# A four-layer transformer kernel: second feed-forward network split, its last part run a batch behind, PSUM banks regrouped by stream, residuals added by identity matmuls

**Trace summary.** One profiled execution on the slowest core, in us unless ns is written; L12 is line 12 of the kernel. 1 busy time (PEld: TensorE's weight loads), 2 busy tenths in 40 slices (PEclk: granted clock), 3 DMA queues, 4 the chain that ended last, 5 costly groups with the idle time before them and its releaser, 6 DMA issues.

```text
span 924.6 us, 28466 instructions
## 1 busy us (share of the span) xinstructions
PE 711.9 (77%) x12787; PEld 558.5 (60%) x12787; DVE 539.8 (58%) x1057; ACT 331.4 (36%) x489; POOL 111.5 (12%) x139
## 2 busy tenths in 40 slices
PE   2555578998689978988689878987789877975685
PEld 1453456676467756676467656676567755762574
DVE  4255565766469455856477556846576647854331
ACT  1312143434235333534244424623344514520251
POOL 2000000121002100111002100210002101220021
PEclk9857697999899978999799979998799979995788
DMA  6000000000000000000000000000000000000000
GB/s 208 1 13 1 1 3 15 1 1 15 15 2 1 14 4 15 1 1 15 14 2 1 14 4 15 1 2 14 15 2 1 14 4 3 1 5 10 2 1 11
DMA packets 13496, 10.65 MB, mean 12 GB/s; under 512 B 753, under 2 KB 12097, under 8 KB 13377
## 3 DMA queue, kind: packets, MB, share of 16 engines
q1 hardware_dynamic: 13376, 8.74, 3.2%
HBM read 6.64 MB, written 2.10 MB: 9 GB/s over the span
## 4 chain that ended last, share of the span: by engine, by line
issue 41%; DVE 27%; PE 24%; POOL 4%; ACT 3%; SPq 1%; POOLq 0%; DMA 0%; DVEq 0%; ACTq 0%
PE quad L1089 3%; DVE shared L573 3%; PE quad L916 2%; DVE hid_q L576 2%; POOL ln_rs L387 2%; DVE hh_nat L574 2%; PE quad L1082 2%; PE quad L1078 2%; PE quad L1079 2%; DVE rope_c L723 2%; DVE q_amax L565 2%; DVE hh_nat L568 2%; DVE ln_st L613 1%; DVE hid_f L749 1%; DVE q_sc L566 1%
## 5 line engine op out<-in xcount | busy, mean ns | idle before, releaser
L710 DVE TENSOR_REDUCE max_w<-quad 128x16 f32<-128x1536 f32 x32 | 56.2, 1756 | 56.2 <-PE quad L970 56.0
L385 POOL TENSOR_TENSOR ln_ve<-ln_mv,eps 128x4 f32<-128x4 f32 (+1 forms) x40 | 7.9, 197 | 643.2 <-DVE ln_mv L618 643.2
L392 POOL TENSOR_TENSOR hid_f<-shared,hid_f 128x512 fp32r<-128x512 f32 x32 | 44.6, 1394 | 132.9 <-ACT hid_f L507 132.7
L1082 PE MATMUL bank<-hid_f,hh_T 128*128 128x512 f32 x128 | 50.9, 398 | 0.4 <-POOL hid_f L392 0.4
L1078 PE MATMUL quad<-hid_f,hh_T 128*128 128x512 f32 x128 | 51.1, 400 | 0.0
L1078 PE MATMUL bank<-hid_f,hh_T 128*128 128x512 f32 x128 | 50.7, 396 | 0.0
L1079 PE MATMUL bank<-hid_f,hh_T 128*128 128x512 f32 x128 | 50.0, 391 | 0.0
L1082 PE MATMUL quad<-hid_f,hh_T 128*128 128x512 f32 x128 | 49.9, 390 | 0.0
L1079 PE MATMUL quad<-hid_f,hh_T 128*128 128x512 f32 x128 | 49.8, 389 | 0.0
L993 PE MATMUL quad<-qT_w,shared_w 32*128 32x96 f32 (+2 forms) x1024 | 36.9, 289 | 16.1 <-ACT hh_nat L498 14.9
L458 ACT ACTIVATE shared<-bank 32x512 f32<-32x512 f32 x32 | 18.8, 588 | 84.8 <-PE bank L819 84.2
(11 more groups left out here) (220 smaller groups left out, 1789.6 us busy)
## 6 DMA issues: line engine op xcount, KB each, us to landing
x_in<-in_L_attn_X_dram SPq DMA_DIRECT2D x8, 256.0 KB, 2.8
hh_nat<-in_L_ffn_h_w_dram SPq DMA_DIRECT2D x2, 1024.0 KB
out_dram<-x_out SPq DMA_DIRECT2D x8, 256.0 KB, 2.4
shared_w<-in_L_ffn_w_w_dram SPq DMA_DIRECT2D x2, 256.0 KB
cst<-in_consts_dram SPq DMA_DIRECT2D x1, 436.0 KB, 3.6
x<-in_L_ffn_w_w_dram SPq DMA_DIRECT2D x1, 256.0 KB
yT_w<-in_L_attn_w_attn_dram SPq DMA_DIRECT2D x1, 192.0 KB, 2.6
shared_w<-in_L_ffn_w_down_dram SPq DMA_DIRECT2D x1, 176.0 KB, 2.5
```

Of the source, the lines that this page charges most:

```text
L392: nc.gpsimd.tensor_tensor(hid_f[1][:, 1, o, :], h_f[:, o, :], hid_f[1][:, 0, o, :], ALU.subtract).then_inc(g_lo, 1)
L710: dve.tensor_reduce(max_w[:, t, :, :], by_head(quad).rearrange("p r m k n -> p r m (k n)"), AX.X, ALU.max, negate=True).then_inc(v["max"], 1)
L1082: last = pe.matmul(ps, w[:, 0, k, :], x[:, 1, k, :], start=False, stop=(k == NK - 1))
```

**Old kernel.**

| what | value |
|---|---|
| median of 3 runs | 929.98 us (927.47 to 939.68) |
| profiled execution, its own time | 926.77 us |
| its span | 924.6 us |
| TensorE (PE) busy | 711.9 us, 77% |
| VectorE (DVE) busy | 539.8 us, 58% |
| ScalarE (ACT) busy | 331.4 us, 36% |
| GpSimd (POOL) busy | 111.5 us, 12% |
| chain that ended last | issue 41%, DVE 27%, PE 24%, POOL 4%, ACT 3% |

**Reference program.**

```python
x = L0_attn_X                                            # (8, 512, 128) float32
x = layernorm(x + L0_attn(x))    # Y = Q @ cumsum(K^T V), 16 heads of 8, mixed by tril(L) tril(L)^T, then Wc
x = layernorm(x + L0_ffn(x))     # FP4: blocks of 16 scaled, rounded to a grid; silu(gate) * up, 352 wide, down
x = layernorm(x + L1_attn(x))    # rotary q and k, softmax over a window of 64 keys back, w_proj
x = layernorm(x + L1_ffn(x))
def L1_ffn(x):                   # t(x, w, s) = (x @ w.T) * s, w of -1, 0, 1 (scaled here)
    h = silu(t(x, w1, s1)) * t(x, w2, s2)                # 128 -> 512
    h = gelu(t(h, h1, sh1))                              # 512 -> 512
    h = gelu(t(h, h2, sh2))                              # 512 -> 512
    return t(h, w3, s3)                                  # 512 -> 128
```

**Patch.** Stream c is cut: the last two of the four blocks of the second hidden layer, the output projection and the last norm become a stream d, which in each pass of the loop works on batch i - 1. They stand in the first half of the list. The hidden blocks are cut in halves (`part`), and some steps of a as well. Each stream has PSUM banks of its own: a two, c and d two, b four (and for its sums one of a's and one of c's); where a step used to take turns between two pairs of banks it now has one pair. Three residuals are added by a matmul with the identity into the same bank, and the norms then read PSUM; the fourth residual is still added by VectorE. The scale s3 is multiplied into w3 once. Half of the expanded keys is written by ScalarE, from a third transposed copy. ScalarE runs one-column activations ahead of the first Exp, Silu and Gelu. The third block of the quantized hidden layer is moved and multiplied with 96 rows in place of 128. The loop has six passes, with three partial bodies written out around it, in place of seven and one.

```diff
-        TURNA_BANK, TURNQ_BANK, GATE_BANK, UP_BANK, TURNH_BANK, DOWN_BANK = 0, 0, (0, 4), (1, 5), (4, 5, 2, 3), 4
-        TURNW_BANK, QK_BANK, VW_BANK, TURNQK_BANK, TURNM_BANK, SUM_BANK, VA_BANK = 6, (6, 7), 5, (4, 6), 4, (2, 3), 0
-        TURNF_BANK, FFN_BANK, HIDDEN_BANK, OUT_BANK = 2, (6, 7, 3, 2), (0, 1, 6, 7), 5
+        TURNA_BANK, KV_BANK, Q_BANK, K_BANK, SCORE_BANK, STATE_BANK, VA_BANK, Y_BANK, ZA_BANK = (
+            A0, (A1, A0), A1, A0, (A1, A0), (A1, A0), A1, A0, A0)
+        TURNQ_BANK, GATE_BANK, UP_BANK, TURNH_BANK, DOWN_BANK = A0, A0, A1, (A0, A1, A1, A0), A1
+        TURNW_BANK, QK_BANK, VW_BANK, TURNQK_BANK, TURNM_BANK, SUM_BANK = Q0, (Q1, Q2), Q3, (Q0, Q1, Q2), Q0, (A1, C1)
+        TURNF_BANK, FFN_BANK, HIDDEN_BANK, OUT_BANK = C1, (C0, C1), (C0, C1), C0
...
-            ("b_turn",), ("a_turn",), ("b_proj",), ("a_proj",), ("b_values",), ("b_turnqk",), ("a_scores",), ("b_max", 0),
-            ("a_state",), ("b_max", 1), ("a_values",), ("b_max", 2), ("b_max", 3), ("b_split",), ("a_y",), ("b_turnm",), ("a_norm",), ("a_normed",),
-            ("a_quant",), ("b_score", 0), ("b_score", 1), ("b_weigh", 0), ("b_score", 2), ("b_weigh", 1), ("b_out", 0),
-            ("a_turnq",), ("b_norm", 0), ("b_weigh", 2), ("b_normed", 0), ("b_out", 1), ("a_gate", 0), ("a_gate", 1), ("a_up", 0),
-            ("b_norm", 1), ("a_up", 1), ("a_gate", 2), ("a_gate", 3), ("b_normed", 1), ("a_up", 2), ("c_turn",), ("a_up", 3),
-            *[("c_gate", o) for o in range(NK)], ("c_hidden", 1, 0), ("a_quanth", 0), *[("c_hidden", 1, o) for o in range(1, NK)],
-            ("a_turnh", 0), ("a_quanth", 1), ("c_hidden", 2, 0), ("c_hidden", 2, 1), ("a_turnh", 1), ("c_hidden", 2, 2),
-            ("a_down",), ("a_norm2",), ("a_normed2",), ("c_hidden", 2, 3), ("c_out",), ("c_norm",), ("c_normed",),
+            ("a_turn",), ("a_proj", 0), ("d_hidden", 2, 2, 0), ("b_turn",), ("a_proj", 1), ("b_proj",), ("b_values",),
+            ("d_hidden", 2, 2, 1), ("b_turnqk",), ("a_scores", 0), ("a_scores", 1), ("b_max", 0), ("d_hidden", 2, 3, 0),
+            ("a_scores", 2), ("a_scores", 3), ("b_max", 1), ("d_hidden", 2, 3, 1), ("a_state", 0), ("b_max", 2), ("d_out", 0),
+            ("a_state", 1), ("b_max", 3), ("a_values",), ("d_out", 1), ("b_split",), ("d_norm",), ("a_y", 0), ("b_turnm",),
+            ("a_y", 1), ("b_score", 0), ("a_norm",), ("d_normed",), ("a_normed",), ("a_quant",), ("b_score", 1), ("b_weigh", 0),
+            ("b_score", 2), ("b_weigh", 1), ("b_out", 0), ("a_turnq",), ("b_norm", 0), ("b_weigh", 2), ("b_normed", 0), ("b_out", 1),
+            ("a_gate", 0), ("b_norm", 1), ("a_up", 0), ("a_gate", 1), ("a_up", 1), ("b_normed", 1), ("a_gate", 2), ("c_turn",),
+            ("a_up", 2), ("c_gate", 0), ("a_gate", 3), ("a_up", 3), ("c_gate", 1), ("a_quanth", 0, 0), ("c_gate", 2), ("c_gate", 3),
+            ("c_hidden", 1, 0, 0), ("c_hidden", 1, 0, 1), ("a_quanth", 0, 1), ("c_hidden", 1, 1, 0), ("c_hidden", 1, 1, 1),
+            ("c_hidden", 1, 2, 0), ("a_turnh", 0), ("a_quanth", 1, 0), ("c_hidden", 1, 2, 1), ("c_hidden", 1, 3, 0), ("c_hidden", 1, 3, 1),
+            ("a_quanth", 1, 1), ("c_hidden", 2, 0, 0), ("c_hidden", 2, 0, 1), ("a_turnh", 1), ("c_hidden", 2, 1, 0), ("a_down",),
+            ("c_hidden", 2, 1, 1), ("a_norm2",), ("a_normed2",),
...
+        BATCH = {"a": 1, "b": 0, "c": 0, "d": -1}
+
+        def body(steps, i, streams="abcd"):
             for name, *which in ORDER:
-                if name in steps:
-                    steps[name](i + 1 if name[0] == "a" else i, *which)
+                if name in steps and name[0] in streams:
+                    steps[name](i + BATCH[name[0]], *which)
+
+        def all_bodies(eng, steps):
+            body(steps, 0, "abc")
+            with eng.Fori(1, B - 1) as i:
+                body(steps, i)
+            body(steps, B - 1, "bcd")
+            body(steps, B, "d")
...
+                act.wait_ge(p["qkT"], 3 * i + 3)
+                for m in range(M // 2, M):
+                    act.activation(kx_w[:, :, m, :], by_chunk(bank[TURNQK_BANK[2]]), ACT.Copy,
+                                   scale=const("row_head")[:, m:m + 1]).then_inc(a["kxw"], 1)
+
+            def b_split(i):
+                act.activation(act_warm[:, :], ident[:, 0:1], ACT.Exp)
...
-                dst = h_f[:, o, :] if n == 1 else hid2_f[:, o, :]
-                act.activation(dst, bank[HIDDEN_BANK[o]][:, :], ACT.Gelu,
+                dst = h_f[:, o, :] if n == 1 else hid2_f[o]
+                act.activation(dst, bank[HIDDEN_BANK[o % 2]][:, :], ACT.Gelu,
...
-                        dve.tensor_copy(dst, turned(g)).then_inc(w_dve, 1)
+                        if g == W3_TURN:
+                            dve.wait_ge(d_ffn, 16 * LOADS["ffn"])
+                            dve.tensor_tensor(dst, turned(g), s3_row[:, :].unsqueeze(1).to_broadcast([P, NK, P]), ALU.mult).then_inc(w_dve, 1)
+                        else:
+                            dve.tensor_copy(dst, turned(g)).then_inc(w_dve, 1)
...
-                dve.tensor_tensor(ln_r[k][:, tiles, :], z, resid[:, tiles, :], ALU.add).then_inc(l_step[k], 1)
-                dve.wait_ge(l_step[k], at + 1)
-                for t in range(tiles.start, tiles.stop):
-                    last = dve.bn_stats(ln_st[k][:, t, :], ln_r[k][:, t, :])
-                last.then_inc(l_step[k], 1)
+                if resid is not None:
+                    dve.tensor_tensor(ln_r[k][:, tiles, :], z, resid[:, tiles, :], ALU.add).then_inc(l_step[k], 1)
+                    dve.wait_ge(l_step[k], at + 1)
+                    for t in range(tiles.start, tiles.stop):
+                        last = dve.bn_stats(ln_st[k][:, t, :], ln_r[k][:, t, :])
+                    last.then_inc(l_step[k], 1)
+                else:
+                    for t in range(tiles.start, tiles.stop):
+                        last = dve.bn_stats(ln_st[k][:, t, :], z[:, t - tiles.start, :])
+                        if t == tiles.start:
+                            last.then_inc(l_step[k], 1)
...
-                    last = dve.tensor_scalar(dst[:, t, :], ln_r[k][:, t, :], ln_mv[k][:, t, 0:1], ln_rs[k][:, t:t + 1],
+                    last = dve.tensor_scalar(dst[:, t, :], z[:, t - tiles.start, :], ln_mv[k][:, t, 0:1], ln_rs[k][:, t:t + 1],
...
-                norm_sums(j, 0, by_tile(bank[1]), x_in)
+                norm_sums(j, 0, by_tile(bank[ZA_BANK]), None)
...
-            def c_out(i):
+            def d_norm(i):
                 dve.wait_ge(p["zf"], i + 1)
                 dve.wait_ge(d_out, 16 * (i + 1))
-                dve.tensor_tensor(x_out[:, :, :], by_tile(bank[OUT_BANK]), s3_row[:, :].unsqueeze(1).to_broadcast([P, NT, P]),
-                                  ALU.mult).then_inc(v["z3"], 1)
-
-            def c_norm(i):
-                dve.wait_ge(v["z3"], i + 2)
-                norm_sums(i, 3, x_out[:, :, :], x3)
+                norm_sums(i, 3, by_tile(bank[OUT_BANK]), x3)
...
+                    since(pe, l_step[1], 4 * j)
...
-                    last = pe.matmul(bank[1][:, t * P:(t + 1) * P], yT_a[:, t * P:(t + 1) * P], out0_T[:, :],
-                                     start=True, stop=True)
+                    pe.matmul(bank[ZA_BANK][:, t * P:(t + 1) * P], yT_a[:, t * P:(t + 1) * P], out0_T[:, :],
+                              start=True, stop=False)
+                    last = pe.matmul(bank[ZA_BANK][:, t * P:(t + 1) * P], ident, x_in[:, t, :], start=False, stop=True)
...
-                if t >= 2:
-                    pe.wait_ge(v["hid4"], NT * j + t - 1)
+                    since(pe, l_step[2], 8 * j - 4)
+                else:
+                    pe.wait_ge(v["hid4"], NT * j + t)
                 lhs = xqT[:, t * P:(t + 1) * P]
-                pe.matmul(bank[GATE_BANK[t % 2]][:, 0:I4], lhs, gate_T[:, 0:I4], start=True, stop=True)
-                pe.matmul(bank[UP_BANK[t % 2]][:, 0:I4], lhs, up_T[:, 0:I4], start=True, stop=True).then_inc(p["gu"], 1)
+                pe.matmul(bank[GATE_BANK][:, 0:I4], lhs, gate_T[:, 0:I4], start=True, stop=True)
+                pe.matmul(bank[UP_BANK][:, 0:I4], lhs, up_T[:, 0:I4], start=True, stop=True).then_inc(p["gu"], 1)
...
-                if o >= 2:
-                    pe.wait_ge(v["h0"], NK * i + o - 1)
+                    since(pe, l_step[3], 4 * i - 3)
                 w = w12_T[:, :, :, o * P:(o + 1) * P]
                 for k in range(2):
-                    ps = bank[FFN_BANK[(2 * o + k) % 4]][:, :]
+                    ps = bank[FFN_BANK[k]][:, :]
+                    if o > 0:
+                        pe.wait_ge(v["h0"] if k else a["silu_f"], NK * i + o)
+                    elif k == 1:
+                        pe.wait_ge(v["xlo"], i + 1)
...
+                ps = bank[HIDDEN_BANK[o % 2]][:, :]
+                if part == 0:
+                    if n == 1:
+                        pe.wait_ge(a["silu_f"] if o == 0 else v["h0"] if o == 1 else a["gelu1"], NK * i + (NK if o < 2 else o - 1))
```

(111 more changed lines are left out.)

189 lines of the change are left out of this document (90 added, 99 removed).

**Effect.** The kernel now needs 6.3% more time.

The changed kernel takes 987.36 us (median of 5 runs, 982.57 to 999.21) against 929.19 us of the kernel before, a ratio of 1.063 (95% interval 1.058 to 1.068): slower by 58 us.

What follows compares the result with a forecast made beforehand. No engine is full: TensorE's in-order work plus unfilled waits make the period. 6+1.5+1.5-2.2-1.5 = 5.3 us a batch, 37 us over seven loop periods, some 3 more in the last body: 890 us, range 862 to 918.

Steps and rivals of the forecast that it cites:

- moved work absorbed: 24 hidden matmuls and the projection, 9.1 us, move into the maxima's waits; two thirds absorbed: 6 us a batch saved.
- the clock: TensorE, busier in the windowed attention's stretches, should keep its granted clock up: 1.5 us a batch saved.
- the residual adds: Three adds a batch, 0.69 us each, leave VectorE, all in chains that something waits for: 1.5 us saved.
- identity matmuls: 12 added TensorE matmuls a batch for the residuals, at 0.18 us each: 2.2 us lost.
- shared banks: Gate, up and first feed-forward layer share two banks per stream, each step waits for its readers: about 1.5 us lost.
- The strongest way to the other side: Single banks make gate, up, hidden layers chains; keys, values await second norm: 6 us lost, about 937 us; slower chance 0.09.

**Why the prediction was wrong.**

The prediction was 890 us (862 to 918); the changed kernel took 987.36 us. Its sum was 6 us a batch for moved work absorbed, 1.5 us for the clock, 1.5 us for the residual adds, less 2.2 us of identity matmuls and 1.5 us for shared banks. In what follows a point is 1% of the time before.

**The main cause: one pair of PSUM banks for gate and up, and one for the first feed-forward layer.** This was the term of 1.5 us a batch. With the second pairs of banks alone given back, the kernel took 945.10 us, 1.023 of the time before in place of 1.063: 4.0 points, 37 us, or 4.6 us for each of eight batches, three times the term. The four kernels of single or double pairs and new or old order of steps, all with the split (pass: a sixth of the six passes of the loop; stretches: those of gate, up and first layer, with their clocks):

| banks, order | ratio | pass, us | stretches, us | clock |
|---|---|---|---|---|
| single, new (the changed kernel) | 1.063 | 112.6 | 40.0 | 0.77, 0.81 |
| double, new | 1.023 | 105.8 | 34.0 | 0.82, 0.94 |
| single, old | 1.050 | 108.9 | 29.3 | 1.00, 1.00 |
| double, old | 1.009 | 103.5 | 24.1 | 1.00, 1.00 |

(The pass of the first row is from a profile of 999.21 us, 1 to 2 us too long against the median. The kernel before has 102.2, 23.5 and 1.00.) In the old order the banks cost 5.2 us in these stretches with the clock at full speed on both sides, so the waits are enough: each gate block waits until ScalarE has read its bank and VectorE has multiplied out of the other, and 4.1 of the 5.2 us are in the stretch of gate and up. TensorE waited 27.9 us in all for that product there, 20.1 us in the changed kernel and 3.8 us in the kernel before. The longest wait of the changed kernel, 3.23 us for the first layer's product (22.4 us in all), with 13 matmuls at the low clock behind it, takes both edits: it goes with the banks alone and with the order alone. No run gave back one of the two pairs by itself.

**The order of the steps was not in the sum at all.** The prediction read the new list for the moved steps alone. The same edit puts the first attention's norm behind the first score, the second half of the windowed attention's norm one gate block earlier, ahead of the first product of gate and up, and the start of the quantization ahead of the third first-layer product. The old order there, with single banks kept, gave 977.65 us (1.050): 1.3 points, some 12 us. With double banks it gave 1.009 in place of 1.023, clear of the intervals. Order and banks together are 5.4 of the 6.3 points, so the two add up. In the stretches of gate, up and first layer the new order costs more, 9.9 us a pass with double banks, and in the other three stretches of those two profiles it is shorter, 71.9 us against 78.2. No single step of the order was found to carry its part: moving the quantization's start alone gave 1.064, since the 22.4 us wait on the third product came back as a longer wait, 39.1 in place of 12.7 us, at the transposes of the quantized rows.

**The moved work: its mechanism held, and its worth depends on the rest.** The moved matmuls do fill waits: with the split undone in the changed kernel TensorE waited 16.9 us for the maxima in place of 2.2, and the clock of the six passes was 0.85 in place of 0.90. That kernel took 1040.29 us (1.127), so the split earned 59 us there, more than the 7.5 us a batch of the first two terms over seven passes. But with banks and order as before, undoing the split gave 949.72 us (1.020) against 931.77 us (1.009): 1.1 points by the ratios, 18 us by the medians. One step of the term was wrong: it took two thirds of the moved work as absorbed and one third as having covered the second norm. By the trace of the kernel before it is more nearly the other way round: 12 of the 24 hidden matmuls and the projection, 6.3 of the 9.1 us, stood behind the down projection, and some 5 us of them ran while that norm was computed. Afterwards the first projection waits for the norm, whose bank it now shares, and its eight matmuls take 3.46 us at the low clock where they took 1.89.

**Residuals and identity matmuls.** Terms of 1.5 and 2.2 us that nearly cancel: with VectorE's adds put back the kernel took 988.67 us, 1.071 (1.056 to 1.085), beside 1.063. That is consistent with the sum of the two, and resolves neither. The 0.18 us for one identity matmul was a misread row: the four entries of 0.73 us are two matmuls of the program, each recorded as two. From start to start such a matmul takes 0.22 us, so twelve are 2.6 us. A cost beside them was left out: the four row operations of a norm take 1.37 us out of PSUM and took 1.11 us out of SBUF. That agrees with the Trainium skill (Advanced Engine Details and Errata, "VectorE Performance Modes"), where the mode that uses two read ports asks for source and destination both in SBUF. An add of two 128x512 tensors takes 0.69 us whether one of them lies in PSUM or both in SBUF.

**The strongest way to the other side was named rightly and sized wrongly.** It said that single banks make gate, up and the hidden layers chains with a low clock and keep the projection waiting for the second norm, and end at 937 us. Both waits were seen. It took that loss as 6 us against a gain of 5.3, and gave slower a chance of 0.09.

**The miss added up.** Forecast and measurement are 98 us apart. By the ratios some 26 us are the banks (37 in place of 1.5 a batch over seven passes, 10.5) and 12 the order. The rest, some 59 us, is what the other terms promised for a kernel with the banks and order of before, 51 us faster, where 0.9 points, 8 us, slower was measured: the split earned 10 to 18 us there in place of 55, and without it the remaining edits cost 2.0 points, 18 us, in place of 5. So the banks are the main cause of the slowdown, and the worth of the split once banks and order are sound is the largest part of the forecast's error. In the changed kernel itself the split's term was near the mark.

What stays open: with banks and order as before, and the split kept, the kernel is still 0.9 points over the one before. TensorE is busy for 86.9 us a pass in place of 85.0 (521.23 and 510.15 us over six passes). That difference of 1.8 us is near the identity matmuls and the third transposed copy, but no run took these out in that kernel. Its gate matmuls also wait 6.8 us in all for the windowed attention's norm, which now reads one of their banks; the kernel before has no such wait. How the order's part divides among its steps is open too.

**What to carry to other kernels.**

When steps that took turns between two pairs of banks get one pair, write out the cycle for one pair: matmul, activation, product, next matmul. If the other streams do not fill that cycle, price the wait and, beside it, the matmuls behind it at the low clock. Before moving work into a gap, ask what it covered where it stood, and whether the matmuls next in line will wait for that instead. And a new list of steps is a change of its own: diff it step by step on every engine, and take a wait as gone only when its next consumer does not wait instead.

**What the runs showed of the hardware.**

A wait of 3.23 us was followed by some 6 us of matmuls at 0.43 us from start to start in place of 0.23, so the low clock took nearly as much again (13 matmuls, 13 x 0.20 = 2.6 us) as the wait itself. Shorter waits between the same steps, 27.9 us over the run and none above 1.3 us, went with a clock of 1.00 in the stretch of gate and up when the order of steps was the old one, and with 0.77 in the new order, where they came to 20.1 us. The split with banks and order of the changed kernel raised the granted clock of the six passes from 0.85 to 0.90, and there it was worth 59 us; with banks and order of before it was worth 10 to 18 us. I had not expected one edit's worth to vary so much with the others.
